# Two-layer graph attention on eight cores: side jobs, bias rows and the last unit's sums and output copies in other slots

## The diff under test

Slot numbers only. Some side jobs of every unit start one to seven slots earlier or up to four later; two bias rows of layer 1 are finished one slot later; means and norms of some chunks move. In the last group the moved half is weighed at slot 5 instead of 7 and its sum copied at slot 7 instead of 8; the second late sum is made at 43 instead of 42 and copied by ACT at 46 instead of 42; of the turned copies ACT makes those of slots 33, 36, 39, 40 and 42 instead of 35, 36, 38, 39 and 40 (48 stands for none), and DVE makes the rest.

```diff
--- before.py
+++ after.py
@@ -42,39 +42,39 @@
 
 SCHEDULES = {
     (0, 0): [
-        ("v", "own", 0, 0), ("v", "own", 1, 2), ("v", "own", 2, 4), ("k", "own", 1, 4), ("v", "own", 3, 5),
-        ("q", "own", 1, 9), ("q", "own", 2, 15), ("k", "own", 2, 16), ("v", "next", 0, 24),
-        ("q", "next", 0, 25), ("q", "next", 1, 28), ("k", "next", 0, 33), ("v", "next", 1, 34),
-        ("v", "next", 2, 35), ("k", "next", 1, 43), ("v", "next", 3, 45)],
+        ("v", "own", 0, 0), ("v", "own", 1, 3), ("v", "own", 2, 4), ("k", "own", 1, 4), ("v", "own", 3, 5),
+        ("q", "own", 1, 10), ("q", "own", 2, 15), ("k", "own", 2, 15), ("v", "next", 0, 25),
+        ("v", "next", 1, 28), ("q", "next", 0, 29), ("k", "next", 0, 31), ("v", "next", 2, 32),
+        ("q", "next", 1, 34), ("k", "next", 1, 44), ("v", "next", 3, 46)],
     (0, 1): [
         ("q", "own", 2, 1), ("k", "own", 2, 10), ("r", "post", 0, 11), ("r", "post", 1, 12),
-        ("r", "post", 2, 14), ("w", "post", 0, 17), ("w", "post", 1, 20), ("w", "post", 2, 21),
-        ("w", "post", 3, 22), ("x", "next", 0, 24), ("x", "next", 1, 27), ("x", "next", 2, 29),
-        ("v", "next", 0, 29), ("v", "next", 1, 29), ("x", "next", 3, 30), ("v", "next", 2, 30),
-        ("k", "next", 0, 33), ("k", "next", 1, 33), ("q", "next", 0, 35), ("q", "next", 1, 38),
-        ("v", "next", 3, 46)],
+        ("r", "post", 2, 13), ("w", "post", 0, 17), ("w", "post", 1, 18), ("w", "post", 2, 20),
+        ("w", "post", 3, 21), ("x", "next", 0, 25), ("x", "next", 1, 27), ("x", "next", 2, 29),
+        ("v", "next", 0, 29), ("v", "next", 1, 29), ("x", "next", 3, 29), ("v", "next", 2, 30),
+        ("k", "next", 0, 33), ("k", "next", 1, 34), ("q", "next", 0, 35), ("q", "next", 1, 38),
+        ("v", "next", 3, 45)],
     (1, 0): [
-        ("q", "own", 2, 1), ("k", "own", 2, 1), ("r", "post", 0, 8), ("r", "post", 1, 11),
-        ("r", "post", 2, 14), ("w", "post", 0, 18), ("w", "post", 1, 19), ("w", "post", 2, 20),
+        ("q", "own", 2, 1), ("k", "own", 2, 1), ("r", "post", 0, 9), ("r", "post", 1, 11),
+        ("r", "post", 2, 14), ("w", "post", 0, 18), ("w", "post", 1, 18), ("w", "post", 2, 20),
         ("w", "post", 3, 21), ("x", "next", 0, 24), ("x", "next", 1, 26), ("v", "next", 0, 27),
-        ("x", "next", 2, 27), ("v", "next", 1, 29), ("x", "next", 3, 30), ("v", "next", 2, 32),
-        ("q", "next", 0, 35), ("k", "next", 0, 36), ("k", "next", 1, 42), ("q", "next", 1, 46),
+        ("x", "next", 2, 27), ("v", "next", 1, 28), ("x", "next", 3, 30), ("v", "next", 2, 32),
+        ("q", "next", 0, 35), ("k", "next", 0, 36), ("k", "next", 1, 42), ("q", "next", 1, 45),
         ("v", "next", 3, 46)],
     (1, 1): [
-        ("q", "own", 2, 1), ("k", "own", 2, 16), ("n", "post", 0, 16), ("n", "post", 1, 25),
-        ("n", "post", 2, 29), ("n", "post", 3, 30), ("m", "own", 0, 41), ("m", "own", 1, 46)],
+        ("q", "own", 2, 3), ("k", "own", 2, 14), ("n", "post", 0, 16), ("n", "post", 1, 18),
+        ("n", "post", 2, 28), ("n", "post", 3, 30), ("m", "own", 0, 40), ("m", "own", 1, 43)],
 }
 
 
 SPLIT_ATTENDED = (13, 14, 15)
 
-BIAS_SLOTS = (37, 38, 45, 47)
-
-NORM_SLOT = 34
-
-MEAN_AT = ((20, 21, 22, 24), (20, 21, 24, 24))
-
-NORMED_AT = ((23, 25, 27, 29), (21, 24, 26, 27))
+BIAS_SLOTS = (38, 39, 45, 47)
+
+NORM_SLOT = 35
+
+MEAN_AT = ((20, 21, 22, 24), (20, 20, 24, 24))
+
+NORMED_AT = ((23, 25, 27, 29), (23, 24, 26, 26))
 
 NORMED_SLOT = 36
 
@@ -82,15 +82,15 @@
 
 O_COPY_AT = 12
 
-LAST_WEIGH_AT = (2, 7, 8)
-
-LATE_AT = (41, 42, 47)
-
-LATE_COPY_AT = (41, 42)
+LAST_WEIGH_AT = (2, 5, 7)
+
+LATE_AT = (41, 43, 47)
+
+LATE_COPY_AT = (41, 46)
 
 DVE_LAG = 1
 
-LAST_ON_ACT = (35, 36, 38, 39, 40, 48)
+LAST_ON_ACT = (33, 36, 39, 40, 42, 48)
 
 SWAPPED = (2, 2)
```

## What the kernel has to compute

```python
def layer0(x, adj):            # 16 graphs, 512 nodes, 384 features, 12 heads of 32
    q, k = x @ Wq.T, x @ Wk.T
    v = x @ Wv.T + bv
    scores = q k^T * 384 ** -0.5 + (adj + adj)
    scores = where(any(scores != 0 in the row), scores, -inf)
    out = nan_to_num(softmax(scores)) @ v
    return out @ Wo.T + bo

def layer1(x, adj):
    q, k, v = x @ Wq + bq, x @ Wk + bk, x @ Wv + bv
    scores = q k^T / sqrt(32) + beta * adj
    scores = where(adj > 0, scores, -9e15)
    return softmax(scores) @ v

x = layernorm(x + layer0(x, adj))
x = layernorm(x + layer1(x, adj))
```

## The kernel as it stood

| | before |
|---|---|
| median of 3 runs | 301.71 us (301.58 to 301.93) |
| profiled execution, its own time | 301.95 us |
| span of its slowest core | 300.2 us (cores 299.1 to 300.2) |
| PE busy | 276.9 us (92%) |
| DVE busy | 227.3 us (76%) |
| ACT busy | 227.3 us (76%) |
| POOL busy | 112.6 us (38%) |
| granted PE clock, mean by core | 0.964 to 0.969 |

### Its profile

One profiled execution on the slowest core, in us unless ns is written; L12 is line 12 of the kernel. 1 busy time (PEld: TensorE's weight loads), 2 busy tenths in 40 slices (PEclk: granted clock), 3 DMA queues, 4 the chain that ended last, 5 costly groups with the idle time before them and its releaser, 6 DMA issues.

```text
span 300.2 us, 6451 instructions; the slowest of 8 cores (299.1 to 300.2 us)
## 1 busy us (share of the span) xinstructions
PE 276.9 (92%) x2180; PEld 186.8 (62%) x2180; DVE 227.3 (76%) x590; ACT 227.3 (76%) x556; POOL 112.6 (38%) x105
## 2 busy tenths in 40 slices
PE   7869999799999969999999997999999999989880
PEld 7638765567565648667666665868656656546560
DVE  1385588645869687797399787699787799899793
ACT  3346799679899795398679999278888999987722
POOL 1374496411138653519337705030414501032032
PEclk9987999999999997999999997799999999999997
DMA  7981049749068383219326818202825707438302
GB/s 159 261 238 60 1 146 261 182 114 209 31 150 195 79 203 98 81 45 207 100 71 140 206 35 204 49 2 65 202 90 115 164 2 173 111 88 188 113 2 106
DMA packets 18689, 37.14 MB, mean 124 GB/s; under 512 B 4320, under 2 KB 10208, under 8 KB 18656
## 3 DMA queue, kind: packets, MB, share of 16 engines
q1 hardware_dynamic: 18656, 36.72, 49.3%
HBM read 12.06 MB, written 1.57 MB: 45 GB/s over the span
## 4 chain that ended last, share of the span: by engine, by line
PE 73%; DVE 6%; ACT 5%; issue 5%; SPq 4%; DMA 3%; POOL 2%; ACTq 0%; DVEq 0%; POOLq 0%
PE ps_work L721 31%; PE ps_s L830 15%; PE ps_work L838 13%; PE ps_work L857 6%; PE ps_work L869 6%; SPq L490 3%; ACT minus_s L972 2%; DMA oT<-in_L_gnn_Wk_dram 2%; POOL xT_lo L591 2%; DVE w_lo L1055 1%; PE ps_work L886 1%; PE ps_work L751 1%; DVE minus_s L1072 1%; DMA moved_probs<-swapped 1%; DVE swapped L1091 1%
## 5 line engine op out<-in xcount | busy, mean ns | idle before, releaser
L972 ACT ACTIVATE minus_s<-minus_s,minus_max 128x512 f32<-128x512 f32 x192 | 137.2, 717 | 28.6 <-DVE minus_max L1072 23.8
L1072 DVE CUSTOM_DVE_ANT_0 minus_s<-ps_s,bias 128x512 f32<-128x512 f32 x192 | 123.1, 683 | 46.2 <-PE ps_s L830 35.0
L838 PEld LDWEIGHTS ps_work<-ident,minus_s 128*128 128x128 f32 x416 | 48.7, 144 | 29.3 <-issue 15.7
L830 PE MATMUL ps_s<-k_sb,q_sb 32*128 32x512 f32 x384 | 65.2, 642 | 1.7 <-DVE minus_max L1072 0.9
L838 PE MATMUL ps_work<-ident,minus_s 128*128 128x128 f32 x416 | 63.9, 283 | 2.6 <-ACT minus_s L972 1.1
L986 ACT ACTIVATE turned_probs<-ps_work 128x512 f32<-128x512 f32 x91 | 53.4, 587 | 12.5 <-PE ps_work L838 12.4
L1091 DVE STREAM_TRANSPOSE swapped<-minus_s 128x512 f32<-128x512 f32 x88 | 57.3, 687 | 2.8 <-ACT minus_s L972 2.8
L972 ACT ACTIVATION_READ_ACCUMULATOR minus_s<-minus_s,minus_max 128x1 f32 x192 | 36.8, 192 | 0.0
L830 PEld LDWEIGHTS ps_s<-k_sb,q_sb 32*128 32x128 f32 x384 | 20.5, 185 | 17.3 <-issue 9.9
L587 POOL TENSOR_SCALAR bias<-raw 128x512 f32<-128x512 f32 x8 | 15.5, 1934 | 27.8 <-DMA raw<-in_adj_dram 16.7
L646 POOL TENSOR_TENSOR v_sb<-scratch,bv_row 128x512 f32<-128x512 f32 x12 | 15.2, 1296 | 21.0 <-ACT scratch L943 21.0
(11 more groups left out here) (100 smaller groups left out, 345.4 us busy)
## 6 DMA issues: line engine op xcount, KB each, us to landing
moved_probs<-swapped SPq DMA_DIRECT2D x176, 128.0 KB, 2.4
raw<-in_adj_dram SPq DMA_DIRECT2D x7, 512.0 KB, 4.2
x_rows<-in_x_dram SPq DMA_DIRECT2D x2, 768.0 KB, 8.1
out_dram<-x_rows SPq DMA_DIRECT2D x8, 192.0 KB, 2.1
turned_probs<-in_x_turned_dram SPq DMA_DIRECT2D x3, 256.0 KB, 5.4
scratch<-in_x_turned_dram SPq DMA_DIRECT2D x1, 768.0 KB, 6.2
turned_probs<-in_L_gnn_Wv_dram SPq DMA_DIRECT2D x1, 576.0 KB, 9.9
x_rows<-in_L_gnn_Wo_dram SPq DMA_DIRECT2D x1, 576.0 KB, 5.3
```

Source lines behind the costliest of these rows:

```text
L830: pe.matmul(ps_s[:, t % GH, :], q_sb[rows, g, P * c:P * c + P], k_sb[rows, g, :], start=True, stop=True, tile_position=(HD * h, 0)).then_i ...
L838: mm = pe.transpose(to[:, P * kc:P * kc + P], probs[:, t // GH % HELD, t % GH, P * kc:P * kc + P], ident[:])
L972: act.activation(probs[:, t // GH % HELD, t % GH, :], minus_s[:, t // GH % HELD, t % GH, :], ACT.Exp, bias=minus_max[at], scale=-1.0, accu ...
L1072: dve.tensor_tensor_reduce(minus_s[:, t // GH % HELD, t % GH, :], ps_s[:, t % GH, :], bias[:, 2 * half + c, :], -1.0, BIG, ALU.add, ALU.mi ...
```

## Timing with the edit

The kernel needs nearly the same time, 0.42% less.

The changed kernel takes 300.20 us (median of 9 runs, 299.79 to 300.86). The kernel before took 301.50 us in as many runs beside it (300.56 to 301.93). The ratio is 0.9958 with a 95% interval of 0.9947 to 0.9969: 0.42% faster, about 1.3 us. Every kernel here has some executions in which the cores of one die show a lower clock and the time is some per cent longer; the ratios leave those out, and are not quotients of the medians given beside them.

A forecast was written before the change was run, and what follows sets the result against it. The prediction took TensorE (PE) to bound the kernel, busy 276.9 of 300.2 us. The last group's 1.0 - 0.6 - 0.3 = +0.1 us, against a 0.2 us gain between units, gave 301.6 us, no change, range 299.9 to 303.1 us.

The forecast's parts named there:

- The bound: Whole kernel: TensorE (PE) bounds it, busy 276.9 of 300.2 us, and without a gap from 195 to 228 us.
- The low parts of the output product: Ahead of the first output products: ACT's queue is gapless before the third high part, so an earlier third "r" job gains nothing.
- All moves between the units at 0: Side jobs moved between units only reorder the same work: 0 us, with some 0.7 us of scatter either way.
- The moved data land at 278.6 us whatever the slot: Last group: data for the product of moved probabilities land at 278.6 us in any slot; PE now waits 0.81 us.
- The product at slot 5 instead of 7 costs 1.0 us: Last group: two of four turns come behind the wait for moved data, so the last scores are 1.0 us later.
- case of "slower": Slot 5 costs 1.0 us, tail returns nothing, a PE gap between units brings clock 0.61: 303.2 us; slower chance 0.29.
- One copy fewer on DVE and a wait less on ACT, 0.6 and 0.3 us: Kernel's tail: six turned copies instead of seven, -0.6 us; ScalarE's 0.62 us wait moves behind the exponentials, -0.3 us.
- The total: Whole kernel: 301.6 us, no change, range 299.9 to 303.1 us; chance of within 0.2% was 0.34.
- faster by over 0.2%: Whole kernel: the outcome that the time falls by more than 0.2%, given a chance of 0.37.
- The sum of +0.1 us for the last group: Last group: later scores 1.0 us, one copy fewer -0.6 us, ScalarE's moved wait -0.3 us, together +0.1 us.

## Afterwards

### Why the prediction was nearly right, and where it missed

**The cause of the outcome.** The kernel went from 301.50 to 300.20 us (ratio 0.9958, 0.42% faster) because two groups of side jobs now feed later stages sooner, and because these gains are larger than what the change pays for one bad slot. The last unit's row jobs (they turn weighed sums back into rows, between the block transposes whose results are moved by DMA) at slots 18 and 28 instead of 25 and 29, alone, gave a ratio of 0.9963 (0.9948 to 0.9979); the second to fourth output products of unit (0,1) one or two slots earlier, alone, gave 0.9982 (0.9969 to 0.9994). The product of the moved probabilities two slots earlier, alone, cost 1.11%. Taken back out of the changed kernel, the row jobs raise the ratio from 0.9958 to 1.0039 and the output products to 1.0079: the kernel after is faster only with both in place. A third cause is seen in the traces, but its worth in the kernel's time was not tried apart: in unit (0,0) a wait of PE of 1.73 us became one of 0.6 us, and with the old slots 13 of 40 cores (five kernels of eight) took 1.5 us more behind it at the half clock, with the new ones none of 40.

**The bound.** The prediction called the kernel bound by PE, full from 195 to 228 us. That stands: PE has no gap in that stretch after the change either (33.00 of 33.00 us). What moved the time ahead of the last maxima were PE's few waits and the clock behind them.

**The low parts of the output product.** It said that the third "r" job one slot earlier doesn't bring the output products sooner, since ACT's queue sets the third high part. From that high part to the first product's weights it took 2.09 us before and after. The step held.

**All moves between the units at 0.** The prediction put the moves ahead of the last unit at 0 (and took 0.2 us off the total for them), since the only two stretches where PE waits were those ahead of the first output products. This step failed, and the reading under it was wrong. PE also waited 1.73 us in unit (0,0), where a product for the next graph stood ahead of POOL's last low part of that graph's input; that is longer than the wait in unit (1,0), 0.8 to 1.2 us by core, which the prediction counted. And it waited 0.8 us, in two pieces, for normed rows in unit (0,1), which hang on the output products. With these products one or two slots earlier and nothing else changed, the stretch behind them was 0.61 us shorter and the kernel 0.18% faster; on six of eight cores these waits were gone. All moves of the first three units together gave 0.9983 (0.9954 to 1.0012), about 0.5 us by the ratio, which alone isn't clear of zero.

**The moved data land at 278.6 us whatever the slot.** True for the slot of the product, but the change also moves what sets the landing. The product starts 13.3 us after the end of DVE's last block transpose, in both kernels on the same core. One row job (0.93 us of DVE) stood ahead of that transpose, and with it a wait of DVE for scores (0.72 us). It went from slot 25 to 18, and the last two pairs of transposes now follow after 3.64 us instead of 5.39 us. The two row jobs' moves alone made the kernel 1.1 us faster. The sum had no term for it. Of what was tried apart this is the largest miss, and it was in the diff: a job that stands between DVE and its last transposes.

**The product at slot 5 instead of 7 costs 1.0 us.** The mechanism was right. The product of the moved probabilities goes two slots earlier, so two turns (transposes of probabilities, 1.0 us) fall behind the wait for the moved data; it grew to 2.04 us on a core of the kernel with this move alone. The size was off by a factor of three: 3.3 us (ratio 1.0111) with this move alone. What was left out is the clock. After the longer wait it fell to 0.50, the 1.2 GHz level, on five of eight cores, and on one of them the product took 3.02 us instead of 1.93 us. The prediction kept the half clock for its case of "slower", and put it between the units, not behind the wait that it had just lengthened. In the changed kernel itself the wait was 1.5 to 2.1 us on six cores and the product took 1.93 us; the stretch around the product, from the 40th to the 44th row maximum of DVE in the last unit, was 6.75 us against 6.70 us before. With the product back in its old slot it was 5.80 us, so the early slot alone costs 0.95 us there, close to the 1.0 us of the sum. That kernel took 299.71 us (ratio 0.9942, 0.9926 to 0.9958), which is not clearly faster than the changed one.

**One copy fewer on DVE and a wait less on ACT, 0.6 and 0.3 us.** This step was too large by a factor of three. From the last row maximum to the end it took 15.51 us before and 15.26 us after, in the median of 8 cores, 15.16 us with the last unit's moves alone. So some 0.3 us of the 0.9 us arrived at the end. In the changed kernel DVE waits 0.55 us for PE in the middle of its copies, where the sum had it full. That wait wasn't tried apart.

**The total.** The terms that failed partly cancelled, so that the time fell inside the range is in part luck; it lies 1.4 us below the 301.6 us of the sum, and in the case, faster by over 0.2%, that had the largest of the three chances (0.37). The sum of +0.1 us for the last group is near what the last unit's moves together gave (ratio 1.0003, 0.9988 to 1.0017), but not by its own terms: 1.1 us of gain that it didn't have stood against a cost of the early product that it had too small.

### What to carry to other kernels

When a diff moves slots, follow each moved job on every engine that it passes through, and ask what stands behind it in that queue: here a row job ahead of the last transposes (0.93 us of DVE, and a wait of 0.72 us beside it) delayed 16 transfers, and through them a matmul 13 us later. List all waits of the engine that bounds the kernel, the short ones too, and not just two. The Trainium skill, page "Perfetto Trace Analysis", section "Optimization Strategy", asks for this too: find the gaps on the engine in question and what each waits for. This case agrees: two waits of 0.6 and 0.2 us led to a move that gained 0.18%. A long wait can also stand where the view names no releaser: the 1.73 us in unit (0,0) carry "issue". A wait of 2 us on PE is to be priced with the stretch behind it at either clock, and as a kernel on eight cores ends with the slowest, a risk that falls on one core in eight is nearly the price for all. With the last unit's moves alone the median of the cores' spans fell by 0.7 us, the slowest's by 0.25 us, and the time not at all (ratio 1.0003).

Moves in a schedule that was shaped as a whole don't add: the output products back in their old slots cost 1.21% in the changed kernel and the move gave 0.18% in the old one.

### What the runs showed of the hardware

The granted clock didn't follow from the program alone. In the changed kernel the clock of two of eight cores fell to 0.50 between 266 and 270 us; they took 11.35 us from the 32nd to the 40th row maximum of the last unit, six ran at 1.00 and took 9.78 us; core 7 and core 0 run the same instructions in the same order ahead of it. A slower core was in part repaid: cores 1 and 7 came so late to the product that the moved data had landed (waits of 0.15 us and none, against 1.5 to 2.1 us on the others), and their next stretch took 5.8 us instead of 6.6 to 7.2 us. A fixed transfer time soaks up what an engine loses in front of it.

The same wait ended in either clock. The 1.73 us in unit (0,0) came on all 40 cores of five traces, equal to 0.03 us, and the half clock followed on 13 of them. At the product of the moved probabilities, 2.04 us with the early product alone were followed by half clock on core 2, and 2.10 us in the changed kernel on core 0 weren't. So the length of one wait alone doesn't tell the clock behind it in these runs. What decides it on a core stays open.
